# Opening loads, the hand-over and the last heads in another order, and TensorE's step in the attention by key, values, by query

### Which function is being tuned?

```python
def reference(x, ...):                       # x: [4, 1, 1024, 64]
    # token block, T = 1024, D = 64
    q, k, v = x @ Wq + bq, x @ Wk + bk, x @ Wv + bv
    retained = (d_gamma * (q @ k.T)) @ v
    y = retained @ Wo + bo
    h = where(y >= 0, y, prelu_a * y)
    # attention over 8 heads of 8, 1024 tokens, with a relative position bias
    n = layernorm(h)
    q, k, v = split(n @ qkv_w + qkv_b)
    a = softmax(q * scale @ k.T + bias)
    h = h + (a @ v) @ proj_w + proj_b
    # 8 experts, two of them chosen for each token
    xn = layernorm(layernorm(h)) * gamma + beta
    w = softmax of the two largest of (xn @ Wr + br), 0 elsewhere
    return h + sum_e w[e] * (gelu(xn @ W1[e] + b1[e]) @ W2[e] + b2[e])
```

### What was edited?

- Each load that fills both halves of the partitions from the same source (x, the token weights, the qkv weights) is two DMAs of 64 rows, not one with an outermost dimension of 2. All of gamma is issued ahead of the second x and of the wide weights; the expert weights are issued last.
- The norm's scale and epsilon of the variance are one VectorE instruction, not two of GpSimd; GpSimd keeps the power. The bias is added to the residual after the first maxima are split.
- The turned norm goes to PSUM bank 5 (bank 7 for the last batch), not always 7. The hand-over's orders on TensorE, VectorE and ScalarE are changed.
- In an attention step the values product stands ahead of the scores by query.
- In the last heads the work put between the steps is one or two steps earlier, the first turn of the logits is among it, and GpSimd splits the last head's maxima after it has scaled the attention.

```diff
-            def twice(of):
-                return of.rearrange("(o p) n -> o p n", o=1).to_broadcast([2, D, of.shape[1]])
+            def load_twice(to, of, done):
+                for j in range(2):
+                    sp.dma_start(to[D * j:D * (j + 1), :], of).then_inc(done, 16)
...
-            sp.dma_start(tok_w[:, :], twice(tok_pack)).then_inc(tok_w_loaded, 16)
+            load_twice(tok_w, tok_pack, tok_w_loaded)
             load_x(0)
...
-            sp.dma_start(gamma_sb[:, 0:2, :], gamma_v[:, 0:2, :]).then_inc(gamma_loaded[0], 16)
-            sp.dma_start(wide_w[:, :], wide_pack).then_inc(wide_loaded, 16)
-            sp.dma_start(gamma_sb[:, 2:4, :], gamma_v[:, 2:4, :]).then_inc(gamma_loaded[1], 16)
-            load_x(1)
-            for i in range(2, NT // 2):
+            for i in range(NT // 2):
                 sp.dma_start(gamma_sb[:, 2 * i:2 * i + 2, :], gamma_v[:, 2 * i:2 * i + 2, :]
                              ).then_inc(gamma_loaded[i], 16)
+            load_x(1)
+            sp.dma_start(wide_w[:, :], wide_pack).then_inc(wide_loaded, 16)
...
             def power(n):
-                over, add = (inv_d, eps_s) if n < B else (inv_d2, eps2_s)
-                pool.wait_ge(var_ready, n + 1)
-                gp.tensor_tensor(varm[:, par, :], var[:, par, :], over[:, :], ALU.mult).then_inc(vare_ready, 1)
-                pool.wait_ge(vare_ready, n * 2 + 1)
-                gp.tensor_tensor(vare[:, par, :], varm[:, par, :], add[:, :], ALU.add).then_inc(vare_ready, 1)
-                pool.wait_ge(vare_ready, n * 2 + 2)
-                return gp.tensor_tensor(rstd[:, par, :], vare[:, par, :], half_pow[:, :], ALU.pow)
+                pool.wait_ge(vare_ready, n + 1)
+                gp.tensor_tensor(rstd[:, par, :], vare[:, par, :], half_pow[:, :], ALU.pow).then_inc(rstd_ready, 1)
...
             def norm_var(n):
...
+                dve.wait_ge(var_ready, n + 1)
+                V.tensor_scalar(vare[:, par, :], var[:, par, :], 1.0 / D if n < B else (1.0 + EPS) / D,
+                                EPS if n < B else EPS * EPS, ALU.mult, ALU.add).then_inc(vare_ready, 1)
...
+            first_maxima(0, 2)
             activate(B - 1)
             first_center(B - 1)
-            first_maxima(0, 1)
             rest_part(B - 2)
-            first_maxima(1, 2)
             norm_var(B - 1)
+            norm_scale(B - 1)
+            first_maxima(2, 3)
             low_part(B - 2)
-            first_maxima(2, 3)
-            norm_scale(B - 1)
-            first_maxima(3, 5)
+            first_maxima(3, 4)
             rest_part(B - 1)
-            first_maxima(5, 7)
+            first_maxima(4, 8)
+            turn_maxima(0, 0, None)
             low_part(B - 1)
-            first_maxima(7, 8)
-            turn_maxima(0, 0, None)
             first_maxima(8, 2 * NT)
...
-                        if ahead:
-                            scores_upper(g + 2, s, (u + 2) % RING)
-                            scores_lower(g + 2, s, (u + 2) % RING)
                         if s == 0 and not start:
                             values(it, g - 1, NT - 2, (u - 1) % RING)
                         if s == 1 and not start:
                             values(it, g - 1, NT - 1, (u - 1) % RING)
                         if s > 1:
                             values(it, g, s - 2, u)
+                        if ahead:
+                            scores_upper(g + 2, s, (u + 2) % RING)
+                            scores_lower(g + 2, s, (u + 2) % RING)
...
-            WITHIN = {(2, 2): [(project_attention, 0)], (2, 3): [(project_attention, 1)],
-                      (2, 5): [(project_attention, 2)], (3, 0): [(turn_norm, 0)], (3, 2): [(turn_norm, 1), (logits, 0)],
-                      (3, 5): [(turn_norm, 2), (logits, 1)], (3, 7): [(logits, 2)]}
+            WITHIN = {(2, 1): [(project_attention, 0)], (2, 2): [(project_attention, 1)],
+                      (2, 4): [(project_attention, 2)], (2, 6): [(turn_norm, 0)], (3, 1): [(turn_norm, 1), (logits, 0)],
+                      (3, 3): [(turn_norm, 2), (logits, 1)], (3, 5): [(logits, 2)], (3, 7): [(turn_logits, 0)]}
...
-            turn_logits(0)
             up(0)
```

More of the change, by code:

```diff
@@ L111, in vit_tower_kernel @@
         ones_done = sb("ones_done", [P, 1], fp32)
[L112 to L115, removed]
         zeros = sb("zeros", [P, NT], fp32)
@@ L134, in vit_tower_kernel @@
         var = sb("var", [P, 2, NT], fp32)
-        varm = sb("varm", [P, 2, NT], fp32)
         vare = sb("vare", [P, 2, NT], fp32)
@@ L312, in proj_bank, with turn_bank @@
             return 2 if b < B - 1 else 7
+        def turn_bank(n):
+            return 7 if n == B - 1 else 5
         def up_bank(k):
@@ L322, in _ @@
         def _(sp):
-            def twice(of):
-                return of.rearrange("(o p) n -> o p n", o=1).to_broadcast([2, D, of.shape[1]])
+            def load_twice(to, of, done):
+                for j in range(2):
+                    sp.dma_start(to[D * j:D * (j + 1), :], of).then_inc(done, 16)
             def load_x(b):
-                sp.dma_start(x_rows[:, T * b:T * (b + 1)], twice(x_t[:, T * b:T * (b + 1)])).then_inc(x_loaded[b], 16)
-            sp.dma_start(tok_w[:, :], twice(tok_pack)).then_inc(tok_w_loaded, 16)
+                cols = slice(T * b, T * (b + 1))
+                load_twice(x_rows[:, cols], x_t[:, cols], x_loaded[b])
+            load_twice(tok_w, tok_pack, tok_w_loaded)
             load_x(0)
             gamma_v = gamma_t.rearrange("(s p) t -> p s t", p=P)
-            sp.dma_start(gamma_sb[:, 0:2, :], gamma_v[:, 0:2, :]).then_inc(gamma_loaded[0], 16)
-            sp.dma_start(wide_w[:, :], wide_pack).then_inc(wide_loaded, 16)
-            sp.dma_start(gamma_sb[:, 2:4, :], gamma_v[:, 2:4, :]).then_inc(gamma_loaded[1], 16)
-            load_x(1)
-            for i in range(2, NT // 2):
+            for i in range(NT // 2):
                 sp.dma_start(gamma_sb[:, 2 * i:2 * i + 2, :], gamma_v[:, 2 * i:2 * i + 2, :]
                              ).then_inc(gamma_loaded[i], 16)
-            sp.dma_start(qkv_w[:, :], twice(aug_pack[0:D, :])).then_inc(aug_loaded, 16)
+            load_x(1)
+            sp.dma_start(wide_w[:, :], wide_pack).then_inc(wide_loaded, 16)
+            load_twice(qkv_w, aug_pack[0:D, :], aug_loaded)
             sp.dma_start(qkv_b[:, :], aug_pack[D:D + 1, :]).then_inc(aug_loaded, 16)
-            sp.dma_start(up_w[:, 0:UPS + E], up_pack).then_inc(up_loaded, 16)
             sp.dma_start(rpb_s[:, :], rpb_rev).then_inc(small_loaded, 16)
@@ L347, in _ @@
                 load_x(b)
+            sp.dma_start(up_w[:, 0:UPS + E], up_pack).then_inc(up_loaded, 16)
             for counter in (*exp_done, *pv_done, *o_copied, *max_turned, *o_stored):
@@ L553, in power, with bias_residual @@
                 par = n % 2
-                over, add = (inv_d, eps_s) if n < B else (inv_d2, eps2_s)
-                pool.wait_ge(var_ready, n + 1)
-                gp.tensor_tensor(varm[:, par, :], var[:, par, :], over[:, :], ALU.mult).then_inc(vare_ready, 1)
-                pool.wait_ge(vare_ready, n * 2 + 1)
-                gp.tensor_tensor(vare[:, par, :], varm[:, par, :], add[:, :], ALU.add).then_inc(vare_ready, 1)
-                pool.wait_ge(vare_ready, n * 2 + 2)
-                return gp.tensor_tensor(rstd[:, par, :], vare[:, par, :], half_pow[:, :], ALU.pow)
-            for b in range(B):
-                power(b).then_inc(rstd_ready, 1)
+                pool.wait_ge(vare_ready, n + 1)
+                gp.tensor_tensor(rstd[:, par, :], vare[:, par, :], half_pow[:, :], ALU.pow).then_inc(rstd_ready, 1)
+            for n in range(B):
+                power(n)
+            def bias_residual(b):
                 h_b = h_all[:, NT * b:NT * (b + 1), :]
@@ L568, in _ @@
                                  ALU.add).then_inc(h_biased, 1)
-            def split_maxima(g2):
-                for v in range(2):
[L573 to L590, removed]
@@ L592, in _, with split_maxima, step @@
-            split_maxima(0)
-            with pool.Fori(1, G // 2) as g2:
-                split_maxima(g2)
+            def split_maxima(g2, v):
+                g = g2 * 2 + v
+                pool.wait_ge(s1_reduced[0], g * (NT // 2) + NT // 2)
+                pool.wait_ge(s1_reduced[1], g * (NT // 2) + NT // 2)
+                pool.wait_ge(max_turned[v], g2 + 1)
+                k = g * 3
+                def step(n, ins):
+                    ins.then_inc(max_seq, 1)
+                    pool.wait_ge(max_seq, k + n)
+                p0, p1, p2 = (max_p[:, v, 0:PARTS * NT].rearrange("p (j i m) -> p j i m", j=2, i=PARTS)[:, :, i, :]
+                              for i in range(PARTS))
+                full, rest, zero = (m.rearrange("p (j c) -> p j c", j=2)
+                                    for m in (nmax[:, v, :], max_rest[:, v, :], zeros[:, :]))
+                step(1, gp.tensor_tensor(p0, full, zero, ALU.add))
```

(78 more changed lines are left out.)

### Where does the old version spend its time?

One profiled execution on the slowest core, in us unless ns is written; L12 is line 12 of the kernel. 1 busy time (PEld: TensorE's weight loads), 2 busy tenths in 40 slices (PEclk: granted clock), 3 DMA queues, 4 the chain that ended last, 5 costly groups with the idle time before them and its releaser, 6 DMA issues.

```text
span 617.3 us, 12951 instructions
## 1 busy us (share of the span) xinstructions
PE 534.8 (87%) x4236; PEld 173.8 (28%) x4240; DVE 457.3 (74%) x522; ACT 356.0 (58%) x627; POOL 81.1 (13%) x195
## 2 busy tenths in 40 slices
PE   4777989865499999999999999999999884999996
PEld 3212323322122223222222232323222431232221
DVE  0225658586889999999999999999999556465754
ACT  1101122112178888888888888888888653344442
POOL 9500012022010101010101010101010350020100
PEclk9988989895579999999999999999999988799999
DMA  6521007635512232222222222222234000000001
GB/s 171 166 82 55 11 10 220 170 104 170 148 48 78 64 89 72 80 68 81 69 80 69 80 69 81 68 81 68 81 93 122 22 10 28 20 0 18 18 3 32
DMA packets 50915, 46.33 MB, mean 75 GB/s; under 512 B 26085, under 2 KB 38854, under 8 KB 50886
## 3 DMA queue, kind: packets, MB, share of 16 engines
q1 hardware_dynamic: 50886, 45.94, 25.5%
HBM read 29.75 MB, written 16.17 MB: 74 GB/s over the span
## 4 chain that ended last, share of the span: by engine, by line
PE 58%; DVE 5%; ACT 4%; issue 4%; DMA 1%; SPq 1%; ACTq 0%; DVEq 0%
PE ps L1404 20%; PE ps L1389 13%; PE ps L1312 8%; PE ps L1537 5%; PE ps L1563 5%; ACT probs L728 4%; DVE nmax L862 2%; PE ps L1393 1%; PE ps L1419 1%; PE ps L1326 1%; PE ps L1550 1%; DVE probs L1136 1%; DMA maxima<-max_t 1%; PE ps L1444 1%; SPq L413 1%
## 5 line engine op out<-in xcount | busy, mean ns | idle before, releaser
L862 DVE TENSOR_REDUCE nmax<-ps 128x1 f32<-128x1024 f32 x256 | 301.5, 1217 | 23.1 <-PE ps L1312 17.3
L728 ACT ACTIVATE probs<-ps 128x512 f32<-128x512 f32 x512 | 277.8, 596 | 55.8 <-PE ps L1389 45.9
L1404 PE MATMUL ps<-probs,v_ring 128*32 128x256 f32 x2048 | 165.1, 395 | 0.0
L1312 PE MATMUL ps<-k_ring,q_ring 48*128 48x512 bf16 x512 | 104.2, 395 | 19.9 <-DVE nmax L862 19.8
L1389 PE MATMUL ps<-q_ring,k_ring 51*128 51x512 bf16 x512 | 102.9, 387 | 14.6 <-ACT probs L728 13.7
L1389 PEld LDWEIGHTS ps<-q_ring,k_ring 51*128 51x128 bf16 x512 | 30.6, 93 | 125.2 <-issue 85.1
L1404 PEld LDWEIGHTS ps<-probs,v_ring 128*32 128x32 f32 x2048 | 40.6, 108 | 87.9 <-ACT probs L728 48.5
L1136 DVE TENSOR_TENSOR probs<-probs,ps 128x1024 f32<-128x1024 f32 x32 | 39.0, 1220 | 30.0 <-PE ps L1550 26.8
L748 ACT ACTIVATE probs<-ps,wide_w 128x1024 f32<-128x1024 f32 x32 | 35.5, 1114 | 44.5 <-PE ps L1537 43.1
L882 DVE TENSOR_TENSOR gated<-ps,gamma_sb 128x1024 f32<-128x1024 f32 x32 | 38.6, 1218 | 18.8 <-PE ps L1230 12.8
L1241 PE MATMUL ps<-gated,v_s 128*64 128x512 f32 x128 | 37.2, 661 | 16.9 <-DVE gated L882 16.0
(11 more groups left out here) (163 smaller groups left out, 361.3 us busy)
## 6 DMA issues: line engine op xcount, KB each, us to landing
k_ring<-qk_parts SPq DMA_DIRECT2D x64, 96.0 KB, 2.4
q_ring<-qk_parts SPq DMA_DIRECT2D x64, 96.0 KB, 2.4
gamma_sb<-gamma_t SPq DMA_DIRECT2D x4, 1024.0 KB, 20.6
v_padded<-v_pad SPq DMA_DIRECT2D x4, 1024.0 KB, 4.8
v_ring<-v_padded SPq DMA_DIRECT2D x32, 128.0 KB, 3.2
outputs<-o_t SPq DMA_DIRECT2D x32, 128.0 KB
qk_parts<-qk_h SPq DMA_DIRECT2D x8, 384.0 KB, 4.4
x_ring<-bias_parts SPq DMA_DIRECT2D x32, 96.0 KB, 2.9
```

The lines of the kernel that those rows point to most:

```text
L728: A.activation(probs[:, s % 4, HALF * j:HALF * (j + 1)], ps[:, key_bank(s, j), :], ACT.Exp).then_inc(exp_done[j], 1)
L862: V.tensor_reduce(nmax[:, par, s:s + 1], ps[:, bank:bank + 2, :].rearrange("p a n -> p (a n)"), AX, ALU.max, negate=True).then_inc(s1_redu ...
L1312: return mm(ps[:, bank + j, :], q_ring[rows, u, P * s:P * (s + 1)], k_ring[rows, u, HALF * j:HALF * (j + 1)], start=True, stop=(s > 0 or j ...
L1404: last = mm(ps[VC * j:VC * (j + 1), PVB, 0:2 * P], v_ring[:, u, m, :], probs[:, m % 4, 2 * P * j:2 * P * (j + 1)], start=(m == 0), stop=(m ...
```

### How long did it take before?

| | before |
|---|---|
| median of 3 runs | 620.64 us (620.45 to 623.21) |
| the profiled execution's own time | 619.11 us |
| its span | 617.3 us |
| TensorE busy | 534.8 us (87%) |
| VectorE busy | 457.3 us (74%) |
| ScalarE busy | 356.0 us (58%) |
| GpSimd busy | 81.1 us (13%) |
| mean busy from 200 to 300 us: TensorE, VectorE, ScalarE | 95.87, 92.63, 86.87 us |

### What was predicted before the run?

TensorE was taken as busiest in the attention (96 of 100 us), with waits for loads and cross-engine chains ahead of it. Terms -17, -5, -5, -2 sum to 29 us from 620.6: 592, with a little given back 593.5, range 585 to 604.

### Did it help?

The kernel now needs 6.5% less time.

The changed kernel takes 583.4 us (median of 10 runs, 579.86 to 589.59). The kernel before, run beside it, takes 623.81 us (620.45 to 630.0; its first three runs, which the prediction started from, had a median of 620.64). The ratio is 0.935, 95% interval 0.931 to 0.939. The prediction was 593.5 us, range 585 to 604: the direction was right, the gain was larger than the range held. The profiled executions took 619.11 and 583.74 us, with spans of 617.3 and 582.0 us. Executions of one kernel differ with TensorE's granted clock (the kernel before on one chip: 617.88 to 619.94 us at a mean clock of 0.942, 629.07 and 629.86 us at 0.926).

The account below looks back on a forecast made before the run.

Parts of the forecast that it names:

- The hand-over: From the last gate to the first exponential: two maxima up front and two GpSimd steps fewer per last norm chain, -5 us.
- The opening: Start of the kernel: split loads land before their readers; 9 us at the start, 6 at gamma, some 2 at tables, -17.
- The attention's ring of heads: Attention steps: values ahead of by-query scores come about 0.2 us earlier, ending waits once per head; over 30 heads, -5 us.
- The feared case: Attention: by-query scores behind values come too late for VectorE, 256 steps lose 0.2 us each, 650 us; chance of slower 0.04.
- The last heads: End of attention: third logits go two steps of 1.15 us earlier and their turn leaves the tail, -2 us.
- The 1.5 us given back for slower steps of TensorE: Whole kernel: a little of the opening's gain may be lost to TensorE's slower steps, so 593.5 us instead of 592.

### Why was the prediction right in its direction and too small in its size?

The forecast was 593.5 us, range 585 to 604, and 583.4 us were measured. The main cause of the shorter time is that the loads which fill both halves of the partitions were split in two: this change alone took the kernel from 621.78 to 601.04 us. In what follows a gate is VectorE's multiplication of a tile's scores by gamma, and batch 2 begins with its first gate.

**The opening: mechanism right, size a little low (forecast -17, measured -19.5).** Each load that fills both halves of the partitions from one source was one DMA with an outermost dimension of 2 and ran on few engines: 512 KB of x issued at 1.5 us landed at 19.3 us, while the DMA engines were a tenth busy from 14 us on. The forecast gave 9 us to x, 6 to gamma and 2 to the small tables. With the split alone batch 2 began 20.15 us earlier; with the new order of the loads alone the kernel took 621.84 us against 621.78. The split is the cause of the opening's gain, more than half of the whole. The term was low because VectorE's waits for the small tables behind these loads were 4.4 us in all (2.47 and 1.97), and TensorE's clock was lower around the waits: it was 0.89 in the first batch, against 1.00 in the changed kernel, and the four products behind gamma's wait took 1.43 us, where four take 1.08 at full clock. The Trainium skill, page "DMA: Bandwidth & Descriptors", section "Rules for kernel authors", states this: an outermost dimension below 16, such as a leading broadcast of c copies, confines a DMA to at most c engines. The trace agrees, with a tenth of 16 engines busy.

**The step that failed: "With two maxima up front and two GpSimd steps taken off each of the last norm chains I take -5".** It put the gain behind the opening too low and into the hand-over alone. The hand-over lost 7.6 us; the stretch ahead of it, from batch 2 to the last gate, for which nothing was forecast, lost 6.0: 13.6 for 5. By the runs these 13.6 us are made of three parts:

- GpSimd's part of the norm, 6.7 us (4.2 ahead of the hand-over, 2.5 in it). With it put back into the changed kernel, the kernel took 590.16 us (the kernel before beside it 620.39) against 583.4 (the kernel before beside it 623.81).
- The new orders of the engines and the second PSUM bank, 5.2 us, 5.1 of them in the hand-over: about what was forecast there.
- The split loads, 1.6 us ahead of the hand-over.

What the forecast left out is above all GpSimd's bias addition, which the change also moves. It ran beside VectorE's scaling of the norm and made that 1.75 us, not 0.69, for each of the four batches. With the addition moved alone the two stretches were 1.2 and 2.8 us shorter (616.8 us against 621.78). What GpSimd's two small products cost beside it wasn't measured alone.

The forecast had also read 1.11 us as the length of GpSimd's first small product. That product takes 0.20 us in the token block; at 144.12 us it ran beside a VectorE subtraction with both inputs in SBUF, which ended as it did (145.17 and 145.23 us):

```profile
143.96 1.21 DVE L928 TENSOR_TENSOR qk_l<-qk_rest,qk_m 128x1024 bf16<-128x1024 f32 x1
```

This reads as the same contention in the other direction. The Trainium skill, page "SBUF — State Buffer", section "Who interferes with whom", says that a VectorE instruction with two SBUF inputs contends with a GpSimd instruction that reads SBUF, and that issue order decides who is held up. The trace agrees on both counts: the addition began 0.06 us ahead of the slow scaling, the subtraction 0.16 us ahead of the slow product.

**The attention's ring of heads: right (forecast -5, measured -6.0).** The forecast was that the values product, put ahead of the scores by query, would end a wait once per head. With it ahead, the output copy no longer waits 0.22 to 0.30 us, a head takes 10.09 us and not 10.30, and over 28 heads that is 5.9 us. Alone it gave 618.84 us against 621.78. VectorE, with 267.8 us of work in 282.6, didn't become the limit; TensorE is now busy 98.9% of it (279.6 us). The feared case, VectorE starved by later scores, didn't come: its waits for the scores by query fell from 17.3 to 10.2 us in all.

**The last heads: the stretch went the other way (forecast -2, measured +3.8).** The forecast was that work placed one or two steps earlier would leave the tail. From the 29th to the last output copy the changed kernel took 46.1 us, the kernel before 39.7, and the granted clock was 0.81 there against 0.96. In both, as in every kernel profiled, the clock stayed once in this stretch at its lower level (0.5, 1.2 GHz). It fell in the time of the three groups of products that project the attention's output, or right behind the third: for some 17 us in the changed kernel and under 4 us in the kernel before. A window of each, with the granted clock third from the end:

```profile
449.00:465.00 16.00, 15.88 (x85) 9.25 (x81) 6.84 (x14) 4.92 (x10) 5.33 (x4) 0.50 0.03 9
```

```profile
496.00:498.00 2.00, 2.00 (x18) 0.30 (x10) 1.79 (x2) 1.10 (x4) 1.19 (x2) 0.50 0.00 0
```

Over all eight profiled kernels the stretch follows the clock: 39.7 and 40.1 us at 0.96, 42.6 and 43.9 at 0.88, 44.9 and 45.2 at 0.85, 45.3 and 46.1 at 0.81. With the bias addition moved alone, which leaves the last heads alone, the clock was 0.81 too. So the longer end isn't shown to be the change's. The earlier placement itself brought about nothing: it took 1.6 us off the tail behind the last copy (102.8 to 101.2 us with the rest of the change in place), but at a like clock the stretch ahead was 0.8 to 1.3 us longer with it. Executions of the changed kernel with the same clock and the old placement took the same time (584.66 and 585.81 us, with the new one 584.25 to 586.05). What decides when the clock falls and how long it stays low is open, and so is whether the faster ring makes it fall sooner: with the values product ahead alone, none of ten executions had a mean clock above 0.935, while ten of 19 of the kernel before had.

**The 1.5 us given back for slower steps of TensorE** were not needed in the token block: its clock there rose from 0.95 to 1.00.

The forecast came to 29 us less the 1.5 given back, and the spans differ by 35.3. The timed medians lie 40.4 us apart, since the profiled execution of the kernel before (619.11 us) was faster than all ten timed ones.

### What carries over to other kernels?

Read the DMA line of the page in slices: long runs of a tenth while an engine waits for a load point to a load on few DMA engines, and here another order of the loads brought nothing. When a VectorE instruction has two durations in one trace, look at what GpSimd does in that moment; moving GpSimd's work to another moment can then be a gain for VectorE (here 1.75 to 0.69 us each time). Compare kernels by marks that both pass, with the granted clock of each stretch, before a difference of a few microseconds is put down to the edit.

### What did the hardware show beside that?

- A VectorE copy of the token weights took 0.22 us in the kernel before and 2.29 us after, although its input came 2.2 us earlier. GpSimd was filling the key ring in two memsets, the first from 2.27 us, the second from 5.83 us; the copy ended at 5.85 us, when the first of them was over. With the loads reordered alone it started at 6.51 us and took 2.91, to 9.42 us, about the end of the second (9.34). So the earlier landing of these weights brought nothing: TensorE's folding began at 6.00 us, before at 6.12.
- SyncE's issue of loads was slow while loads on few engines were pending: two pieces of gamma took 13.18 us to issue in the kernel before, and all four took 2.51 us in the changed one.
